# Low parts of the weight pieces on GpSimd, x loads on ScalarE's queue, another scratch layout and an earlier weight load

## The diff under test

The low parts of all 25 pieces are computed by GpSimd, interleaved with its loads of the pieces. The loads of x from chunk 1 on are issued by ScalarE, no longer by SyncE behind the store of x1. The x1 scratch is laid out by chunk, partition and batch. In the first slot of layer 1, two loads of W_down stand ahead of the next tile's store and load, and its splits stand earlier on ScalarE and VectorE. The names for the low parts below are those of the new code.

```diff
-    x1_dram = scratch("x1_scratch", (BATCH, P, KD * SEQ))
+    x1_dram = scratch("x1_scratch", (NCH, P, PCH * KD * SEQ))
...
 # SyncE
-                sp.dma_start(x1_dram[c * PCH:(c + 1) * PCH].rearrange("b p c -> p b c"),
-                             y_out[:].rearrange("p b k t -> p b (k t)")).then_inc(x1_stored, 16)
+                sp.dma_start(x1_dram[c], y_out[:].rearrange("p b k t -> p (b k t)")).then_inc(x1_stored, 16)
...
-            load_x(1)
...
                 store_x1(c)
-                if c + 2 < NCH:
-                    load_x(c + 2)
...
 # GpSimd
-                after(pool, split_lo_done, n + 1 - NSTAGE)
                 pool.dma_start(stage[n % NSTAGE][:, 0:width], src).then_inc(stage_landed[n % NSTAGE], 16)
...
+            def lo(out, x, hi, done):
+                nc.gpsimd.tensor_tensor(out, x, hi.bitcast(F32), ALU.subtract).then_inc(done, 1)
+
+            def split_lo(n):
+                kind, h, fb = PIECES[n]
+                src, dst = stage[n % NSTAGE], parts[n // 2 % 2]
+                pool.wait_ge(split_hi_done, n + 1)
+                if kind == "wgu":
...
+                    lo(wg_lo[:, h, cols], src[:, 0:width], wg_hi[:, h, cols], split_lo_done)
...
-            for n in range(NP):
-                load_piece(n)
+            for n in range(NP + NSTAGE):
+                if n >= NSTAGE:
+                    split_lo(n - NSTAGE)
+                    pool.wait_ge(split_lo_done, n - NSTAGE + 1)
+                if n < NP:
+                    load_piece(n)
...
-                                   x1_dram[bass.ds(b, 1)].rearrange("b p c -> (b p) c")).then_inc(xt_landed, 16)
+                                   x1_dram[bass.ds(b // PCH, 1), :, bass.ds(b % PCH * (KD * SEQ), KD * SEQ)].rearrange(
+                                       "c p e -> (c p) e")).then_inc(xt_landed, 16)
...
             def slot(i, s, at):
+                if at == 0:
+                    load_wd(2)
+                    load_wd(3)
                 if has(at, 1):
                     store_turned(i + 1)
                 if has(at, 2):
                     load_tile(i + 2)
                 if at == 0:
-                    for q in range(2, 6):
...
+                    load_wd(4)
+                    load_wd(5)
...
 # ScalarE
+            def load_x(c):
+                act.dma_start(x_in[c % 2][:], x_v[:, :, c * N:(c + 1) * N]).then_inc(x_landed[c % 2], 16)
+
+            load_x(1)
...
                     nc.scalar.copy(logitT[:], rot[0:2 * E0, 1, :]).then_inc(logitT_copied, 1)
+                    if c + 2 < NCH:
+                        act.wait_ge(x1_ready, KD * c + KD)
+                        load_x(c + 2)
...
                 if at == 0:
                     silu(0, s, 0)
-                    silu(0, s, 1)
-                    tile_hi(1, 1 - s)
                     act.wait_ge(x1_ready, KD * NCH)
                     split_wd_hi(0)
+                    silu(0, s, 1)
                     split_wd_hi(1)
+                    tile_hi(1, 1 - s)
                     silu(0, s, 2)
...
 # VectorE (its split_lo, the same as GpSimd's above, is gone)
-                for n in pieces_before(c):
-                    split_lo(n)
...
-                for n in pieces_behind(c):
-                    split_lo(n)
...
                     hidden(0, s, 0, at)
+                    split_wd_lo(0)
                     hidden(0, s, 1, at)
+                    split_wd_lo(1)
                     tile_lo(1, 1 - s)
-                    split_wd_lo(0)
-                    split_wd_lo(1)
```

More of the change, by code:

```diff
@@ L265, in _ @@
         def _(sp):
-            def load_x(c):
-                sp.dma_start(x_in[c % 2][:], x_v[:, :, c * N:(c + 1) * N]).then_inc(x_landed[c % 2], 16)
             def store_piece(n):
@@ L423, in load_piece @@
                     src = bgu[h, :, 2 * FO[fb]:2 * FO[fb] + width]
-                after(pool, split_lo_done, n + 1 - NSTAGE)
                 pool.dma_start(stage[n % NSTAGE][:, 0:width], src).then_inc(stage_landed[n % NSTAGE], 16)
-            pool.wait_ge(w0_landed, 16)
-            for n in range(NP):
-                load_piece(n)
+            def lo(out, x, hi, done):
[5 more added lines that the diff above has]
+                if kind == "wgu":
+                    at, width = WGU_COLS[fb]
+                    cols = slice(AW + at, AW + at + width)
+                    lo(wg_lo[:, h, cols], src[:, 0:width], wg_hi[:, h, cols], split_lo_done)
+                elif kind == "agu":
+                    both = dst[:].rearrange("p (e two r) -> p e two r", two=2, r=P)
+                    lo(both[:, :, 1], src[:].rearrange("p (e r) -> p e r", r=P), both[:, :, 0], split_lo_done)
+                elif kind == "adn":
+                    both = dst[:, 0:8 * NF * R1].rearrange("p (e two r) -> p e two r", two=2, r=R1)
+                    lo(both[:, :, 1], src[:, 0:4 * NF * R1].rearrange("p (e r) -> p e r", r=R1), both[:, :, 0], split_lo_done)
+                else:
+                    width = 1024 if kind == "bdn" else 2 * FN[fb]
+                    lo(dst[:, 1024:1024 + width], src[:, 0:width], dst[:, 0:width], split_lo_done)
+            pool.wait_ge(w0_landed, 16)
+            for n in range(NP + NSTAGE):
[4 more added lines that the diff above has]
+                    load_piece(n)
             for s in range(2):
@@ L452, in load_residual, with load_wd @@
                     pool.dma_start(to[SEQ * j:SEQ * j + SEQ], turned[j]).then_inc(done, 16)
+            def load_wd(q):
+                pool.wait_ge(wd_lo_done, q - 1)
+                n = min(2, NF - 2 * q)
+                pool.dma_start(wd_stage[q % 2][:, 0:n], wdn[:, 2 * q:2 * q + n]).then_inc(wd_landed[q % 2], 16)
             pool.wait_ge(batch_landed, 16)
@@ L467, in slot @@
                 if at == 0:
-                    for q in range(2, 6):
-                        pool.wait_ge(wd_lo_done, q - 1)
-                        n = min(2, NF - 2 * q)
-                        pool.dma_start(wd_stage[q % 2][:, 0:n], wdn[:, 2 * q:2 * q + n]).then_inc(wd_landed[q % 2], 16)
+                    load_wd(4)
+                    load_wd(5)
                 if at == 1:
@@ L719, in _ @@
             lo(b0_lo[:], b0_sb[:], b0_hi[:], w0_lo_done)
[L721 to L737, removed]
             def tile_lo(i, s):
```

## What the kernel has to compute

```python
# layer 0, per token
base = einsum('btd,od->bto', x, W)
logits = einsum('btd,ed->bte', x, Wr) + one_hot(language_ids) * 5.0
topw, topi = top_k(logits, 2); gates = softmax over the two, else 0
h = einsum('btd,erd->bter', x, A)
x = x + base + 2.0 * einsum('bter,bte,eor->bto', h, gates, B)
# layer 1, one adapter of 16 per batch
lora_add(base, inp, A, B) = base + 0.5 * B[adapter] @ (A[adapter] @ inp)
gate = lora_add(x @ W_gate.T, x, A_gate, B_gate)
up   = lora_add(x @ W_up.T, x, A_up, B_up)
act  = silu(gate) * up                      # 1376 wide
x = x + lora_add(act @ W_down.T, act, A_down, B_down)
```

## Where the time went without the edit

| | before |
|---|---|
| time, median of 3 runs | 1012.2 us (1008.08 to 1013.03) |
| profiled execution: time, span | 1013.59 us, 1012.1 us |
| busy in the span: PE, DVE, ACT, POOL | 980.7, 434.8, 202.0, 238.5 us |
| x1 stored by SyncE, median issue to landing | 5.9 us |

### One profiled run, no edit

One profiled execution on the slowest core, in us unless ns is written; L12 is line 12 of the kernel. 1 busy time (PEld: TensorE's weight loads), 2 busy tenths in 40 slices (PEclk: granted clock), 3 DMA queues, 4 the chain that ended last, 5 costly groups with the idle time before them and its releaser, 6 DMA issues.

```text
span 1012.1 us, 18359 instructions
## 1 busy us (share of the span) xinstructions
PE 980.7 (97%) x5472; PEld 876.7 (87%) x5472; DVE 434.8 (43%) x1017; ACT 202.0 (20%) x299; POOL 238.5 (24%) x459
## 2 busy tenths in 40 slices
PE   7989989979999999999999999999999999999996
PEld 5767868869999999999999999999999999999996
DVE  5888754543333333333333333333333333333332
ACT  4333322131111111111111111111111111111110
POOL 2001000222222222222222222222322222222212
PEclk9999989999999999999999999999999999999999
DMA  8769986795666666666666666666666666666653
GB/s 270 255 211 226 326 218 188 230 237 179 189 188 186 189 188 187 190 186 189 185 191 186 189 184 190 185 192 182 192 188 187 189 187 189 187 189 185 181 154 86
DMA packets 173379, 198.10 MB, mean 196 GB/s; under 512 B 88483, under 2 KB 135332, under 8 KB 172964
## 3 DMA queue, kind: packets, MB, share of 16 engines
q1 hardware_dynamic: 128784, 104.87, 38.6%
q10 hardware_dynamic: 26500, 46.23, 15.2%
q0 software_dynamic: 18064, 46.62, 15.1%
HBM read 137.74 MB, written 59.90 MB: 195 GB/s over the span
## 4 chain that ended last, share of the span: by engine, by line
PE 83%; DMA 7%; DVE 6%; issue 2%; ACT 1%; ACTq 1%; POOLq 0%; SPq 0%; POOL 0%; DVEq 0%
PE acc L1170 25%; PE rot L1074 8%; PE rot L1075 8%; PE rot L1076 8%; PE acc L1074 5%; PE acc L1075 5%; PE acc L1076 5%; PE aux L1074 4%; PE aux L1075 4%; PE aux L1076 4%; DMA x_in<-xT 3%; PE rot L1148 2%; DMA wd_stage<-wdn 2%; PE aux L1148 1%; PE acc L1148 1%
## 5 line engine op out<-in xcount | busy, mean ns | idle before, releaser
L1170 PE MATMUL acc<-wd,z_hi 128*128 128x272 f32 x1364 | 230.5, 291 | 4.8 <-DVE z_lo L696 4.8
L1170 PEld LDWEIGHTS acc<-wd,z_hi 128*128 128x128 f32 x1364 | 195.8, 190 | 5.2 <-issue 5.1
L1074 PE MATMUL rot<-wg,xs_hi 128*128 128x480 f32 (+3 forms) x384 | 145.2, 378 | 0.0
L1075 PE MATMUL rot<-wg,xs_hi 128*128 128x480 f32 (+3 forms) x384 | 144.0, 375 | 0.0
L1076 PE MATMUL rot<-wg,xs_lo 128*128 128x480 f32 (+3 forms) x384 | 143.7, 374 | 0.0
L1170 PE MATMUL acc<-wd,z_lo 128*128 128x272 f32 x682 | 141.6, 289 | 0.0
L481 POOL DMA_DIRECT2D out<-res x124 | 62.2, 501 | 230.5 <-DVE res L1003 218.8
L1170 PEld LDWEIGHTS acc<-wd,z_lo 128*128 128x128 f32 x682 | 106.9, 189 | 0.0
L445 POOL DMA_DIRECT2D xt_in<-x_scratch x128 | 69.0, 539 | 134.0 <-issue 129.4
L452 POOL DMA_DIRECT2D res<-xt_scratch x124 | 68.7, 555 | 77.8 <-DMA out<-res 68.4
L696 DVE TENSOR_TENSOR xs_lo<-xt_in,xs_hi 128x512 fp32r<-128x512 f32 x32 | 22.1, 691 | 142.9 <-ACT xs_hi L535 142.9
(11 more groups left out here) (227 smaller groups left out, 1450.1 us busy)
## 6 DMA issues: line engine op xcount, KB each, us to landing
act_scratch<-y ACTq DMA_DIRECT2D x31, 704.0 KB, 4.2
z<-act_scratch ACTq DMA_DIRECT2D x124, 176.0 KB, 4.3
b_sb<-b_scratch SPq DMA_DIRECT2D x128, 128.0 KB, 2.6
b_sb<-b_scratch SPq DMA_DIRECT2D x128, 120.0 KB, 2.4
b_sb<-b_scratch SPq DMA_DIRECT2D x128, 96.0 KB, 2.5
adn_sb<-adn_scratch SPq DMA_DIRECT2D x64, 176.0 KB, 4.7
x_scratch<-y_out SPq DMA_DIRECT2D x8, 1024.0 KB, 5.9
xt_in<-x_scratch POOLq DMA_DIRECT2D x128, 64.0 KB, 2.6
```

The costliest lines, as they stand in the source:

```text
L1074: nc.tensor.matmul(out, wh, xh, start=first, stop=False, skip_group_check=True)
L1075: nc.tensor.matmul(out, wh, xl, start=False, stop=False, skip_group_check=True)
L1170: mm = nc.tensor.matmul(down_ps[h], part[:, f], wd[:, w, h * DH:(h + 1) * DH], start=(f == 0 and part is z_hi and w == 0), stop=False, ski ...
```

## Expected

TensorE was taken to bound layer 0, the first 180 us, except where the chain through ScalarE and VectorE comes late. The sum was 1012 - 5 - 4 - 5 + 5 = 1003 us, range 992 to 1017.

## Timing with the edit

The kernel now needs 1.1% more time.

The changed kernel took 1023.1 us, median of 4 runs (1022.3 to 1024.9), against 1012.0 us before: 1.011 times as long, 95% interval 1.007 to 1.014. The profiled execution took 1022.3 us, with a span of 1020.8 us.

What follows compares the result with a forecast made beforehand.

Steps and rivals of the forecast that it cites:

- GpSimd's costs: Against the savings, 5 us back: stages loaded again only behind GpSimd's subtraction, ScalarE possibly waiting for landings and issuing x loads.
- The strongest way to the slower side: On the chunks' chain, GpSimd's subtractions hold up VectorE's two-input operations: some 20 us, 10 returned, about 1022 us; chance a quarter.
- Relieving VectorE: In layer 0, 25 subtractions ahead of gating leave VectorE: 4 us saved, by TensorE's 4.4 us gate wait, not 27.
- The x load on ScalarE's queue with the store in long runs: In layer 0, at TensorE's 4.8 us wait for x_lo and the lowered clock after it: about 5 us saved.
- The earlier loads of W_down: At TensorE's 4.8 us wait for z_lo and the lowered clock after it, loading second-layer weights earlier saves 5 us.

## Afterwards

### Why the prediction was wrong

The forecast was 1003 us; the kernel took 1023.1 us, against 1012.0 before. The main cause of the slowdown: GpSimd's subtractions, which read SBUF, hold up VectorE's instructions that read two operands from SBUF, and the chain that computes the gates has many of these. With the low parts put back on VectorE, and all else of the change left, the kernel took 1011.2 us against 1023.1; with only the low parts moved, in the kernel before, 1026.6 us. With GpSimd busy at the same places but writing only (constants in place of the low parts), it took 997.4 us, and the product ex<-ex,den, the last step but one of the gates, fell from 1.88 to 0.19 us.

- GpSimd's costs were counted as 5 us, for stages loaded again later and for ScalarE waiting on landings. This step failed in kind and in size. In layer 0 ScalarE waited only 0.4 us for landings of the pieces, and 5.9 us, ahead of its copies of the pieces, for x1, after which it issues the next load of x. The cost was VectorE's: its instructions other than the subtractions grew by 42.9 us, and TensorE's wait for the gates from 4.4 to 21.7 us (up to 280 us).
- The strongest way to the slower side was told as this very hold-up, with 1022 us against the measured 1023.1, but given only a chance of a quarter. That the number came so close is in part luck: it was made of 20 us of cost and 10 us of other savings, where the low parts alone cost 15.0 us (1026.6 against 1011.6 us) and the other parts gave back some 4 us, with intervals that overlap; and the subtraction for x_lo, which it named as held up, kept its 0.69 us. The Trainium skill, SBUF — State Buffer, "Who interferes with whom", says that a VectorE instruction with two SBUF inputs contends with a GpSimd instruction that reads SBUF, and not with one that only writes it. By that rule the gate chain is the wrong neighbour for the move. The runs agree on both halves for ex<-ex,den: 0.19 us became 1.88 us in the mean with GpSimd subtracting, and stayed 0.19 us beside memsets.
- Relieving VectorE was counted as 4 us, by the 4.4 us that TensorE waited for gates. The term was too small. With VectorE relieved and its two-operand instructions not held up (GpSimd only writing), the kernel was 13.8 us faster than with the subtractions on VectorE, and layer 0, which does not use the constants, ended 11.3 us sooner. In that pair the gate wait went from 7.8 to 0.3 us, and the granted clock in the three windows from 30 to 120 us from 0.94 to 1.00: the named wait of TensorE was only part of what the chain cost.
- The x load on ScalarE's queue with the store in long runs was counted as 5 us saved, by TensorE's wait for x_lo, the low part of the next chunk's x. In the changed kernel, where TensorE came late to it for the gates, that wait was gone. With the low parts on VectorE and the loads on ScalarE it was 2.1 us in one profile and 7.5 us in another of the same layer 0; with the loads back on SyncE behind the store it was 0.2 us, so it is the scratch layout that removed it. The kernel then took 1001.4 us against 1011.2 with the loads on ScalarE: with the low parts on VectorE, the move itself cost 9.8 us and ate what the layout gave. What it costs beside GpSimd's subtractions was not measured.
- The earlier loads of W_down were counted as 5 us by TensorE's wait for z_lo, the low part of what W_down multiplies. That wait was 3.3 us after, against 4.8 us. With the low parts on VectorE the ratio to the kernel before was 1.001 with the new order and 1.001 with the old one, and what follows layer 0 took 829.8 and 829.5 us: no gain that could be measured.

So the forecast of 1003 us failed at the cost that decided, which it looked for at ScalarE and the loads instead of in VectorE's own instructions, and at the x load, where one part of the change undid what another gave. What the 9.8 us on ScalarE's queue are made of is shown in part: the copies of the pieces start about 1 us later in a chunk, x took 13.7 us to land in place of 9.8 us from 80 to 140 us (medians of two and three loads), and the granted clock from 30 to 120 us was 0.94 in place of 1.00, by which some 5 us of full clock are lost (an estimate: 90 us times 0.06). Why it lands later from that queue was not tested; on SyncE it stands ahead of the stores of the split pieces, on ScalarE beside them.

### What to carry to other kernels

An idle engine is not free capacity if its work holds up the busy one. Before moving elementwise work that reads SBUF to GpSimd, list which VectorE instructions will run beside it and whether they read two SBUF operands or are products or comparisons with a scalar; a hold-up of this kind shows as longer instructions, not as waits of VectorE, so compare mean times of unchanged instructions between the two traces. Time the parts of a change one by one: here the scratch layout with the new order of W_down was 1.1% faster than the kernel before (1001.4 us), and two other parts hid it.

### What the runs showed of the hardware

- GpSimd's subtractions took 2.10 and 2.17 us in the mean, VectorE's for the same pieces 1.07 and 1.11 us. The Trainium skill, GPSIMD Engine Reference, "Engine selection", has two-input elementwise operations at about twice VectorE's time, and the trace agrees.
- Which VectorE instructions were held up beside a GpSimd subtraction: ex<-ex,den, with both tensors in SBUF, began at 120.52 us and ended at 122.36 us, the subtraction at 122.32 us. The product hg_sb<-h_sb,rot, with one tensor in PSUM, took 0.69 us beside a subtraction of 1.72 us, and a reduction and the reciprocal, with one tensor each, kept 0.19 and 0.18 us.
- Some instructions with one tensor operand were held up as well: the comparison of 128x128 elements with a scalar per partition, below in the changed kernel, took 0.29 us before.

```profile
L796 DVE TENSOR_SCALAR work<-ad_row,bin_no 128x128 f32<-128x128 f32 x1 | 2.9, 2940 | 0.0
```

- The product for gate_rows (one tensor operand of 128x512, times a constant) took 0.43 us alone. With only the low parts moved to GpSimd, the one that began beside a subtraction took 2.63 us; in the changed kernel none ran beside a subtraction, and it stayed at 0.43 us. With GpSimd's memsets it grew to 0.61 us in the mean.
- With x1 stored in runs of 512 bytes, SyncE's issue of the x load behind it took 1.68 to 5.45 us in six chunks; the longest in SyncE's timeline of the kernel before:

```profile
97.20 5.45 SPq L267 DMA_DIRECT2D x_in<-xT  x1
```

In runs of 8 KB it took 0.43 to 0.51 us; the longest in SyncE's timeline with the low parts on VectorE and the x loads back on SyncE:

```profile
95.08 0.51 SPq L267 DMA_DIRECT2D x_in<-xT  x1
```
